# Spline table rows of eight products, mixed on VectorE

## What was changed

The products with W move ahead of the edges. After the layer norm, TensorE transposes each tile of h and multiplies it by all eight weight matrices side by side (64 x 512), which VectorE has first turned into differences; VectorE and ScalarE move the results out in turns, and the sync engine stores them as a table of 2 KB rows (25.7 MB; before 3.2 MB). An edge then gathers its 2 KB row into a ring of four slots. VectorE reduces it from 512 to 256, 128 and 64 columns, each time by low + frac x high, with one operation per chunk; TensorE sums the messages, with a column of ones as the count, by destination, four products of 66 columns per visit, into one of four PSUM banks, from which VectorE adds them to the tile three visits later. The one-hot is one operation per visit. ScalarE has no part in the visits. The order on the sync engine (table, then zeroing) stays. The shares of gathers and scatters on GpSimd stay as they were.

```diff
+    spline_tab = nc.dram_tensor("spline_tab", (T * P, KS * F), fp32).ap()
     gat_tab = nc.dram_tensor("gat_tab", (T * P, 2 * F), fp32).ap()
     sum_tab = nc.dram_tensor("sum_tab", (T * P, 2 * F), fp32).ap()
...
+edge_rows = [gath[:, k * J * TC:(k + 1) * J * TC] for k in range(2)]
+edge_rows += [Q[:, :].bitcast(fp32)[:, o:o + J * TC], R[:, 0:J * TC]]
+edge_rows = [a.rearrange("p (j c) -> p j c", j=J) for a in edge_rows]
+made = R[:, 0:SR * TC].rearrange("p (t c) -> p t c", c=TC)
+mixed = R[:, J * TC + 4 * J * MC:J * TC + 4 * J * MC + J * TC // 2].rearrange("p (j c) -> p j c", j=J)
+message = R[:, J * TC:J * TC + 4 * J * MC].rearrange("p (w j c) -> p w j c", w=4, j=J)
...
-    sp.dma_start(spline_tab.rearrange("(t p) f -> p t f", p=P), Hv).then_inc(table_ready, 16)
+    tab_rows = spline_tab.rearrange("(t p) c -> p t c", p=P)
+    for n in range(T // 2):
+        for k in range(2):
+            sp.wait_ge(tab_made[k], n + 1)
+        at = (2 * n) % SR
+        sp.dma_start(tab_rows[:, 2 * n:2 * n + 2, :], made[:, at:at + 2, :]).then_inc(tab_stored[n % (SR // 2)], 16)
...
+    def spline_loop(first, last, cells=None):
+        block0 = cells[2] if cells else 0
+        with pool.Fori(first, last) as i:
+            for h in range(2):
+                for k in range(BG):
+                    s = (h * BG + k) % S
+                    if k == S:
+                        copy_block(1 - h, i * 2 + (h + 1))
+                        if cells:
+                            copy_cells(cells[0], cells[1], (block0 + h + 1) % 2, i * 2 + (block0 + h + 1))
+                    pool.reg_add(pool_count, pool_rows, (h * BG + k) // RS + 1)
+                    pool.wait_ge(loaded_edges, 16 * 9)
+                    pool.wait_ge(block_copied, pool_copied)
+                    pool.wait_ge(row_free[s % RS], pool_count)
+                    lo, hi = k * SB // BG, (k + 1) * SB // BG
+                    for j in range(J):
+                        c = h * BC + k * J + j
+                        nc.gpsimd.indirect_dma_start(
+                            out=edge_rows[s % RS][:, j, :], out_offset=None, in_=spline_tab,
+                            in_offset=bass.IndirectOffsetOnAxis(ap=idx_block[:, c:c + 1], axis=0),
+                        ).then_inc(row_landed[s % RS], 16)
+                        if cells and (j == J - 1 or j == 1 and hi - lo == 2):
+                            scatter((block0 + h) % 2 * SB + (hi - 1 if j == J - 1 else lo))
+            pool.reg_add(pool_rows, pool_rows, 2 * BG // RS)
...
-    pool.wait_ge(table_ready, 16)
-    pool.reg_add(pool_early, pool_early, 1)
-    edge_loop(spline_tab, gath_spline, 0, S0)
+    for k in range(SR // 2):
+        pool.wait_ge(tab_stored[k], 16 * len(range(k, T // 2, SR // 2)))
+    spline_loop(0, S0)
...
+    def make_rows(t):
+        act.wait_ge(tab_times_w, t + 1)
+        if t >= SR:
+            act.wait_ge(tab_stored[(t // 2) % (SR // 2)], 16 * (t // SR))
+        nc.scalar.activation(made[:, t % SR, :], made_banks[t % 4], ACT.Copy).then_inc(tab_made[1], 1)
...
+    for c in range(NT):
+        act.wait_ge(tab_turned, c + 1)
+        if c >= 2:
+            act.wait_ge(tab_times_w, (c - 1) * TG)
+        nc.scalar.activation(turned_rows[c % 2], ps_turned[c % 2][0:F, 0:TG * P], ACT.Copy).then_inc(tab_copied, 1)
+        for t in range(max(c - 1, 0) * TG, c * TG if c < NT - 1 else T):
+            if t % 2 == 1:
+                make_rows(t)
...
+    def turn_rows(c):
+        for k in range(TG):
+            ins = nc.tensor.transpose(ps_turned[c % 2][0:F, k * P:(k + 1) * P], Hv[:, c * TG + k, :], ident[:, :])
+        ins.then_inc(tab_turned, 1)
+    pe.wait_ge(table_rows, 1)
+    for c in range(2):
+        turn_rows(c)
+    pe.wait_ge(terms_ready, 1)
+    for c in range(NT):
+        pe.wait_ge(tab_copied, c + 1)
+        for t in range(c * TG, (c + 1) * TG):
+            if t >= 4:
+                pe.wait_ge(tab_made[t % 2], t // 2 - 1)
+            nc.tensor.matmul(made_banks[t % 4], turned_rows[c % 2][:, (t - c * TG) * P:(t - c * TG + 1) * P], w_terms,
+                             start=True, stop=True).then_inc(tab_times_w, 1)
+        if c + 2 < NT:
+            turn_rows(c + 2)
...
-        for k in range(KS // 2):
-            block = psA[:, bass.ds((v & 1) * GE + k * P, P)]
-            for j in range(J):
-                if k == 0:
-                    pe.wait_ge(oh_ready[j], visit)
-                nc.tensor.matmul(block, z[:, w, j, k * P:(k + 1) * P], oh32[:, j, :],
-                                 start=(j == 0), stop=(j == J - 1))
-                if k == KS // 2 - 1:
-                    nc.tensor.matmul(psE[:, count], oh32r[:, j, :], ones_r[:, :], start=(j == 0),
-                                     stop=(j == J - 1)).then_inc(oh_used[j], 1)
-        pe.wait_ge(zt_ready, visit)
-        for k in range(KS // 2):
-            ins = nc.tensor.matmul(psCD[:, ring(v, 1, 2, GE, F)], zt[:, k * P:(k + 1) * P], w_spline[:, k * F:(k + 1) * F],
-                                   start=(k == 0), stop=(k == KS // 2 - 1))
-        ins.then_inc(spline_sum, 1)
     pe.wait_ge(visits_init, 1)
     with pe.Fori(0, IT) as i:
         group_bounds(pe, i, regs)
         for s in range(S):
-            pe.wait_ge(z_ready, i * S + (s + 1))
+            pe.wait_ge(message_ready, i * S + (s + 2))
             with tiles(pe, regs, s):
-                spline_visit(s % 2)
-    with pe.Fori(0, 2):
-        spline_visit(0)
+                pe.reg_add(visit, visit, 1)
+                v = this_visit(pe, visit)
+                pe.wait_ge(hot_ready, visit)
+                for j in range(J):
+                    ins = nc.tensor.matmul(psAB[:, ring(v, 0, SV, 512, MC)],
+                                           oT32[:, (s % SV) * GE + j * P:(s % SV) * GE + (j + 1) * P],
+                                           message[:, s % SV, j, :], start=(j == 0), stop=(j == J - 1))
+                ins.then_inc(spline_sum, 1)
...
+    dve.wait_ge(loaded_params, 16 * 20)
+    for d in range(D):
+        w = w_terms.rearrange("p (a b c) -> p a b c", b=2, c=F << d)
+        link(V.tensor_tensor(w[:, :, 1, :], w[:, :, 1, :], w[:, :, 0, :], ALU.subtract))
+    V.engine_nop().then_inc(terms_ready, 1)
     dve.wait_ge(loaded_nodes, 32)
     layernorm_relu().then_inc(table_rows, 1)
+    for t in range(0, T, 2):
+        dve.wait_ge(tab_times_w, t + 1)
+        if t >= SR:
+            dve.wait_ge(tab_stored[(t // 2) % (SR // 2)], 16 * (t // SR))
+        V.tensor_copy(made[:, t % SR, :], made_banks[t % 4]).then_inc(tab_made[0], 1)
+    for k in range(SR // 2):
+        dve.wait_ge(tab_stored[k], 16 * len(range(k, T // 2, SR // 2)))
...
+    def add_spline(count, back):
+        u = dve.snap(then[back], min_val=0, max_val=T - 1)
+        v = this_visit(dve, count)
+        dve.wait_ge(spline_sum, count)
+        dve.wait_ge(spline_added, adds)
+        bank = ring(v, SV - 1, SV, 512, F)
+        ones_at = ring(v, SV - 1, SV, 512, 1)
+        o_t, c_t = Av[:, bass.ds(u, 1), :], cnt[:, bass.ds(u, 1)]
+        V.tensor_tensor(o_t, o_t, psAB[:, bank].unsqueeze(1), ALU.add)
+        V.tensor_tensor(c_t, c_t, psAB[:, F:4 * 512][:, ones_at], ALU.add).then_inc(spline_added, 1)
+        dve.reg_add(adds, adds, 1)
...
+    def mix(out, rows, col, d, n):
         for j in range(J):
-            dve.wait_ge(oh_used[j], visit)
-            if chunk_col is None:
-                V.tensor_scalar(oh32r[:, j, :], iota_row[:, :], 0.0, None, ALU.mult).then_inc(oh_ready[j], 1)
-            else:
-                V.tensor_scalar(oh32r[:, j, :], iota_row[:, :], tile_base[:, bass.ds(t, 1)],
-                                dstf[:, bass.ds(chunk_col + j, 1)], ALU.add, ALU.is_equal).then_inc(oh_ready[j], 1)
-        dve.wait_ge(spline_sum, visit)
-        dve.wait_ge(spline_added, visit)
-        u = dve.snap(then[2], min_val=0, max_val=T - 1)
-        v = this_visit(dve, visit)
-        o_t, c_t = Av[:, bass.ds(u, 1), :], cnt[:, bass.ds(u, 1)]
-        V.tensor_tensor(o_t, o_t, psCD[:, ring(v, 2, 2, GE, F)].unsqueeze(1), ALU.add)
-        V.tensor_tensor(c_t, c_t, edge_count[:, ring(v, 2, 4, 1)], ALU.add).then_inc(spline_added, 1)
-    def give_back(s):
-        free_slot((s - LAG) % S)
+            f = frac[:, bass.ds(col * D + (j * D + d), 1)]
+            ins = V.scalar_tensor_tensor(out[:, j, 0:n], rows[:, j, n:2 * n], f, rows[:, j, 0:n], ALU.mult, ALU.add)
+        return ins
...
-            h3 = hat[:, bass.ds(col, J), :, :]
-            V.tensor_tensor(hat2, h3[:, :, 1, :].unsqueeze(3).to_broadcast([P, J, 2, 2]),
-                            h3[:, :, 0, :].unsqueeze(2).to_broadcast([P, J, 2, 2]), ALU.mult).then_inc(hat2_ready, 1)
-            dve.wait_ge(hat2_ready, i * S + (s + 1))
-            V.tensor_tensor(hat8, h3[:, :, 2, :].unsqueeze(3).to_broadcast([P, J, 2, 4]),
-                            hat2.rearrange("p j a b -> p j (a b)").unsqueeze(2).to_broadcast([P, J, 2, 4]),
```

(128 more changed lines are left out.)

14 lines of the change are left out of this document (1 added, 13 removed).

## The program it belongs to

```python
h = relu(layernorm(x))                       # (12500, 64)
w = where(bits > 0, frac, 1 - frac)          # frac = edge_attr (E, 3), bits (8, 3)
B = prod(w, axis=-1)                         # (E, 8): one weight per edge and kernel index
z = (B[:, :, None] * h[src][:, None, :])     # (E, 8, 64)
msg = z.reshape(E, 512) @ W.reshape(512, 64)
agg = segment_sum(msg, dst); cnt = segment_sum(ones, dst)
out = agg / maximum(cnt, 1)[:, None] + h @ root
x = x + elu(batchnorm(out))
```

## The kernel as it stood

| | before |
|---|---|
| median of runs | 11573.65 us |
| profiled execution, own time | 11545.09 us |
| its span | 11543.3 us |
| mean granted TensorE clock | 0.788 |
| busy PE / PEld | 7881.3 (68%) / 6708.6 us (58%) |
| busy DVE / ACT / POOL | 5186.9 (45%) / 3459.0 (30%) / 6822.6 us (59%) |
| queue q1 (dense panels, stores) | 285755 packets, 569.75 MB, 15.7% of 16 engines' span |
| queue q0 (indirect DMAs) | 519824 packets, 272.11 MB, 15.7% of 16 engines' span |

### One profiled run, no edit

The page is one execution under the profiler, slowest core; times in us unless marked ns, Lnnn a source line. Parts: engine busy times, 40 slices in busy tenths (PEclk is TensorE's granted clock), DMA queues, the critical chain, the costliest instruction groups (busy, mean ns, idle before and its releaser), DMA issues. The chain is left out here.

```text
span 11543.3 us, 189943 instructions
## 1 busy us (share of the span) xinstructions
PE 7881.3 (68%) x44374; PEld 6708.6 (58%) x44375; DVE 5186.9 (45%) x12299; ACT 3459.0 (30%) x5411; POOL 6822.6 (59%) x6167
## 2 busy tenths in 40 slices
PE   4877777778887736666767666675666666664666
PEld 3777777777777724555555555554555455453455
DVE  5544444444444464444444443334433333345334
ACT  0000000000000113333333333332553554554454
POOL 3566666666655457777766666664554554553653
PEclk8888888888888867777777787776777777787777
DMA  7211111111111122222222222222554554554554
GB/s 267 100 14 14 14 14 13 13 13 13 13 13 11 7 47 61 60 59 58 58 57 55 56 53 55 54 52 64 149 146 116 137 144 123 139 148 123 138 144 107
DMA packets 808288, 843.74 MB, mean 73 GB/s; under 512 B 313245, under 2 KB 602316, under 8 KB 808139
## 3 DMA queue, kind: packets, MB, share of 16 engines
q1 hardware_dynamic: 285755, 569.75, 15.7%
q0 software_dynamic: 519824, 272.11, 15.7%
q10 hardware_dynamic: 2560, 0.53, 0.0%
HBM read 718.90 MB, written 123.02 MB: 73 GB/s over the span
## 5 line engine op out<-in xcount | busy, mean ns | idle before, releaser
L851 PE MATMUL psAB<-one_hot,arena 128*128 128x128 f32 x15680 | 2469.7, 319 | 682.4 <-issue 385.4
L575 POOL DMA_INDIRECT gath<-sum_tab,idx_block x1792 | 1832.1, 1022 | 1689.5 <-DVEq L1124 827.3
L851 PEld LDWEIGHTS psAB<-one_hot,arena 128*128 128x128 f32 x15680 | 2280.6, 222 | 775.8 <-issue 710.0
L575 POOL DMA_INDIRECT gath<-spline_tab,idx_block x1568 | 1507.8, 962 | 1405.4 <-DVEq L1124 906.1
L549 POOL DMA_INDIRECT dense<-count_block,cell_block x1120 | 1882.6, 1681 | 486.7 <-issue 337.3
L575 POOL DMA_INDIRECT gath<-gat_tab,idx_block x1568 | 1560.9, 995 | 936.4 <-DVEq L1124 478.3
L974 PE MATMUL psCD<-arena_r 128*128 128x512 f32 x5096 | 1648.2, 481 | 471.6 <-ACT arena_r L760 235.5
L974 PEld LDWEIGHTS psCD<-arena_r 128*128 128x128 f32 x5096 | 1163.8, 238 | 837.7 <-issue 579.9
L1185 DVE TENSOR_SCALAR one_hot<-iota_row,tile_base,dstf 128x128 fp32r<-128x128 f32 x1952 | 614.9, 358 | 1183.8 <-remote 795.6
L691 ACT ACTIVATE edge_count<-psE x490 | 83.9, 171 | 3519.2 <-remote 2388.0
L917 PEld LDWEIGHTS psCD<-gath,arena 128*128 128x128 f32 x3936 | 605.7, 226 | 816.1 <-issue 815.2
(11 more groups left out here) (266 smaller groups left out, 11055.4 us busy)
## 6 DMA issues: line engine op xcount, KB each, us to landing
arena<-dst_rows SPq DMA_DIRECT2D x392, 256.0 KB
stage<-dense SPq DMA_DIRECT2D x208, 448.0 KB
hT<-dense SPq DMA_DIRECT2D x208, 448.0 KB
arena<-dense SPq DMA_DIRECT2D x208, 448.0 KB
dense<-stage SPq DMA_DIRECT2D x91, 896.0 KB
early<-dense SPq DMA_DIRECT2D x104, 448.0 KB
gath<-sum_tab,idx_block POOLq DMA_INDIRECT x1792
gath<-spline_tab,idx_block POOLq DMA_INDIRECT x1568
```

The lines of the kernel that those rows point to most:

```text
L575: nc.gpsimd.indirect_dma_start(out=dest[:, s, j, :], out_offset=None, in_=table, in_offset=bass.IndirectOffsetOnAxis(ap=idx_block[:, c:c + ...
L851: nc.tensor.matmul(block, z[:, w, j, k * P:(k + 1) * P], oh32[:, j, :], start=(j == 0), stop=(j == J - 1))
```

## Expected

GpSimd's issue was taken as the limit: the last gather at 138 + 150 + 380 + 2670 + 100 = 3,440 us, 500 us earlier, later stages unchanged. Forecast 11,070 us, between 10,870 and 11,420 us.

## Timing with the edit

| | before | after |
|---|---|---|
| median of runs | 11553.51 us | 11086.7 us |
| lowest to highest | 11517.43 to 11581.03 us (4 runs) | 11038.04 to 11128.3 us (4 runs) |
| profiled execution, own time | 11545.09 us | 11128.3 us |
| its span | 11543.3 us | 11126.5 us |
| first / last spline gather | 138.1 / 3937.7 us | 305.8 / 3515.7 us |

What follows compares the result with a forecast made beforehand.

Steps and rivals of the forecast that it cites:

- TensorE fills the 9.7 us a group before: Old spline stage: TensorE's float32 passes fill the 9.7 us between edge groups, while GpSimd waits for VectorE to free slots.
- GpSimd's floor of 7.95 us a group: New spline stage: gathers 5.0 us plus scatters 2.9 us per group become the limit; 336 groups take 2,670 us.
- 100 us for scatters queued behind longer gathers: New spline stage: an estimated 100 us added because scatters queue behind longer gathers.
- VectorE at 6.4 us a group: New spline stage: mixing 4.2 us, one-hot and two adds 1.4 us, waits and loops about 0.8 us per group.
- The first 56 groups at 380 us: Start of the new spline stage: the zeroing of 83 MB meets these groups, which take 380 us.
- The table at 150 us: Before the first gather: 98 x 8 passes x 0.16 = 123 us, with transposes 150 us.
- The rival, a gather's cost that grows with its bytes to 1.38 us at 2 KB: Spline gathers: 9.6 us per group, with the table about 11,650 us in all; chance of slower 0.13.
- That the DMA engines have room for 2 KB rows: Spline gathers: 512 packets over 16 engines take 3.3 us per group, so bandwidth holds.
- not 500: End of the spline stage: the last gather comes at 3,440 us, 500 us earlier than before.

## Looking back

### Why the prediction came out right, and where its steps were off

**The main cause.** The kernel is 467 us faster because TensorE's products for each visit, a pair of a group of 512 edges and a destination tile (40 passes of float32 products and 4 of counting), shrank to 8 passes and left the path, and the stage then runs at the speed at which GpSimd issues gathers and scatters. The pace fell from 10.07 to 8.24 us a group; 336 groups x 1.83 = 615 us, and 168 us of it were paid for the larger table. With GpSimd's scatters left out of both kernels the pace is 8.58 us before and 7.66 after. So half of the 1.83 us is the faster visits themselves, and the other half is that the scatters put 1.5 us on top of the old visits and only 0.6 on the new. In the steady part GpSimd's busy time and the fixed gaps between its instructions fill the whole stretch, and it waits for no slot. Runs bear it out from three sides: with four of VectorE's twelve mixing operations left out of each group the kernel took 11,048 us, with 256 B rows in place of 2 KB 11,085 us, with the scatters left out 10,963 us, against 11,087 us.

**"TensorE fills the 9.7 us a group before": in part.** With its scatters left out the kernel before took 11,083 us at 8.58 us a group, so some 1.5 us of the 10.07 were GpSimd's doing, although GpSimd itself was seen waiting for slots. With half of TensorE's products by destination left out it took 11,239 us: the products were on the path too. The step should have been "visits and scatters hold it together"; that an engine is seen waiting does not acquit it. How the scatters cost those 1.5 us stays open: with slots given back four groups earlier the kernel was not faster but slower, 11,720 us against 11,581. The sum did not need this step, since it was built from the pace after, not from what was taken away.

**GpSimd's floor of 7.95 us a group (four gathers and 1.46 scatters, each with its gap), plus 100 us for scatters queued behind longer gathers: right in size.** 336 groups were to take 2,770 us and took 2,767. That is the term that carried the forecast. The reason given for the extra 0.3 us is not borne out: with 256 B rows the pace stayed at 8.22 us, so that the 100 us fit is luck. Gathers took 1.00 us on average where 0.96 was forecast and scatters 1.71 where 1.68 was (1.62 before, in the same 800 to 3200 us), 0.2 us a group; why was not isolated.

**VectorE at 6.4 us a group: mis-sized.** With scatters left out its pace shows: 7.66 us, and the rows of a group had then landed 19 us before VectorE took them. The operations were forecast well (twelve mixes 4.2 us; from the traces 1.67 + 1.14 + 0.87 = 3.7 us), but 0.8 us for waits and loops was 2.5 us. GpSimd's limit stood just above it, so the steady groups did not pay.

**The first 56 groups at 380 us, because the zeroing of 83 MB meets their gathers: 443 us, and for another reason.** No working stands behind the 380. These groups have no scatters, and in the kernel after their rows had landed 15 us before VectorE took them (median): VectorE held them. With 256 B rows they took 423 us, so the shared DMA engines are worth about 20 us. With a third of the mixing operations left out, 94 us of VectorE's work, they took 417 us; so its pace is not the sum of its operations, and what makes the rest was not isolated.

**The table at 150 us: 168.** The forecast priced 512 columns as four times a pass of 128 columns, 0.16 us each at a mean granted clock of 0.84. The table's 196 passes start 0.853 us apart by the median, 167 us in all (two sets of four, recorded as 3.62 us, start 3.41 us apart):

```profile
199.32 3.62 PE L860 MATMUL psE<-early,arena 64*128 64x512 f32 x4
202.73 3.62 PE L860 MATMUL psCD<-early,arena 64*128 64x512 f32 x4
```

(timeline of the run without scatters; the kernel after has the same figure). That run's windows give the granted clock: 0.54 in the table's stretch and 0.50 from then on, the 1.2 GHz level:

```profile
110.00:300.00 190.00, 180.78 (x283) 72.66 (x283) 39.09 (x54) 41.08 (x62) 3.75 (x3) 0.54 0.40 150
...
800.00:3200.00 2400.00, 787.07 (x3198) 712.04 (x3198) 1552.49 (x4959) 0.00 (x0) 1247.05 (x1288) 0.50 0.48 138
```

0.853 us x 1.2 GHz / 512 is 2.0 periods a column and recorded pass, 4.0 for the product's two. The Trainium skill, page "FP8 and Floating Point Precision", section "TensorE Precision Notes", says that true float32 takes four passes through the array; the trace agrees, if one period a column is one such pass.

**The rival, a gather's cost that grows with its bytes to 1.38 us at 2 KB, 11,650 us in all: refuted.** It rested on means of 962 ns at 256 B and 1022 ns at 512 B. At 2 KB the median is 982 ns, the same kernel reading 256 B shows 982 ns too, and at 2 KB with the scatters left out it is 957 ns, against 952 ns at 256 B before. The few per cent between such figures do not follow the row.

**That the DMA engines have room for 2 KB rows: right.** They were busy 53% of the time at 128 GB/s, and 17 GB/s with 256 B rows changed nothing that the runs can tell.

Forecast 11,070 us, measured 11,087 us. The closeness owes something to luck: the start cost 18 us more and the first groups 63 us more than forecast, so the last gather came 422 us earlier than before and not 500. The profiled executions differ by 417 us, the medians by 467.

### What to carry to other kernels

Price what remains as carefully as what is removed: here the new pace was GpSimd's count of indirect DMAs times its cost for one, and the old trace gave it as 7.95 us where 8.24 came. An engine that waits can still cost time when it and the chain it feeds are close in pace, so test it by leaving its work out before calling it free. Moving work ahead of a gather in exchange for eight times the bytes is a good trade where the cost of a gather does not grow with the bytes of its rows and the DMA engines have room. The next step here is fewer scatters, and then fewer instructions of VectorE, whose pace of 7.66 us lies close below; fewer instructions alone brought 39 us.

### What the runs showed of the hardware

- An indirect gather of 128 rows took GpSimd 0.98 us by the median at 2 KB a row and 0.98 us at 256 B, with 0.30 us to the next; a scatter-add of 128 single bytes took 1.62 us by the median in the steady part.
- VectorE's multiply-add with a scalar per partition took 0.48 us for 256 float32 columns, and four in a row of 256, 128 and 64 columns took 1.67, 1.14 and 0.87 us. With the scatters left out, and VectorE setting the pace, 2.2 us of the 7.66 us a group were idle time in which it waited for nothing recorded.
- TensorE gave less back here than the work taken from it. With half of the products by destination left out of the kernel before, the granted clock fell from 0.84 to 0.64 and a pass rose from 0.159 to 0.251 us, more than the clock alone would make (0.209 us, an estimate). The Trainium skill, page "TensorE: Matmul & The Clock Gate", section "HAM oscillation — how this bites in real kernels", tells of this: bursts parted by waits for data begin again at the lower level. The trace agrees in the fall of the clock, from 0.84 to 0.64.
- Recorded clocks need a second source. The profiled run of the kernel after shows 1.00 in the spline stage, that without scatters 0.50, yet a pass of its products by destination costs the same 0.246 us of busy time in both (724.54 / 2944 and 787.07 / 3198), and the table's passes start the same 0.853 us apart. In the record that shows 1.00 the first clock event stands at 3,560 us, in the other at 121 us, so the 1.00 fits missing events and not a faster engine. The same is seen elsewhere: of the kernel's four runs one has a mean clock of 0.836 and three 0.682 to 0.683, with 256 B rows two of four have 0.836 to 0.838, with four mixing operations fewer three of four 0.835, and the times do not follow.
